# Layer 3 of a four-layer network: two of eight convolution chunks moved from TensorE to ScalarE and VectorE, and the second product split around the turning of the input

## The edit

Chunks 6 and 7 are no longer split and no longer convolved on TensorE. ScalarE writes the middle tap from the bank of the first product to `s`; VectorE adds the two outer taps with one scalar_tensor_tensor each, also from the bank, the second waiting for the first; ScalarE applies SiLU in place. The two outer-tap parts stand on VectorE behind `eight_bit_input` and ahead of `largest(b, 0)` and `lower_input`. `second_product` runs its chunks 0 to 3 ahead of `turn_input` and 4 to 7 behind it. On GpSimd all four pieces of `lower_results` stand ahead of the power, and ScalarE issues the first `upper_results` of the next pair later. Semaphore counts follow from CV = 6 chunks on TensorE and DV = 2 others.

```diff
@@ -1516,6 +1516,8 @@
         kept = sem("kept")
         hc_hi = sem("hc_hi")
         hc_lo = sem("hc_lo")
+        mid_ready = sem("mid_ready")
+        outer_ready = sem("outer_ready")
         put_ready = sem("put_ready")
         l2_done = sem("l2_done")
         l2_ready = sem("l2_ready")
@@ -1551,6 +1553,8 @@
 
         block = ctx.enter_context(nc.Block())
         CONSTS = 1
+        CV = HC - 2
+        DV = HC - CV
         YCOLS = (E // 2) * D
         PIECES = 4
 
@@ -1611,14 +1615,11 @@
                         lower_results(f, piece)
                 ahead = f is not None and not is_last(f)
                 if ahead:
-                    lower_results(f + 1, 0)
-                    lower_results(f + 1, 1)
+                    for piece in range(PIECES):
+                        lower_results(f + 1, piece)
                 if f is not None:
                     pool.wait_ge(ve_ready, f + 1)
                     nc.gpsimd.tensor_tensor(small[:, 1, :], small[:, 0, :], neghalf[:], ALU.pow).then_inc(rs_ready, 1)
-                if ahead:
-                    lower_results(f + 1, 2)
-                    lower_results(f + 1, 3)
 
             schedule(pool, body)
 
@@ -1633,14 +1634,24 @@
             def upper_hidden(b, c):
                 act.wait_ge(hc_done, HC * b + c + 1)
                 if c >= RING:
-                    act.wait_ge(cv_done, HC * b + c - RING + 1)
+                    act.wait_ge(cv_done, CV * b + c - RING + 1)
                 nc.scalar.copy(hc_part[:, 0, c % RING, :, 1:S + 1], bank[c % 2][:].rearrange("p (q n) -> p q n", q=Q)).then_inc(hc_hi, 1)
 
             def gate(b, c):
-                act.wait_ge(cv_done, HC * b + c + 1)
+                act.wait_ge(cv_done, CV * b + c + 1)
                 if not is_first(b):
                     act.wait_ge(q2_ready, HC * (b - 1) + c + 1)
                 nc.scalar.activation(s[:, c, :], bank[2 + c % 2][:], ACT.Silu, bias=conv[:, c, 3:4]).then_inc(s_ready, 1)
+
+            def middle_tap(b, c):
+                act.wait_ge(hc_done, HC * b + c + 1)
+                if not is_first(b):
+                    act.wait_ge(q2_ready, HC * (b - 1) + c + 1)
+                nc.scalar.activation(s[:, c, :], bank[c % 2][:], ACT.Copy, scale=conv[:, c, 1:2]).then_inc(mid_ready, 1)
+
+            def gate_outer(b, c):
+                act.wait_ge(outer_ready, 2 * (DV * b + c - CV) + 2)
+                nc.scalar.activation(s[:, c, :], s[:, c, :], ACT.Silu, bias=conv[:, c, 3:4]).then_inc(s_ready, 1)
 
             def eight_bit_hidden(b, c):
                 act.wait_ge(sr_ready, HC * b + c + 1)
@@ -1663,8 +1674,6 @@
                     for q in range(Q):
                         act.wait_ge(l2_done, Q * f + q + 1)
                         nc.scalar.copy(l2[:, q, :], bank[6 + q][:]).then_inc(l2_ready, 1)
-                if ahead:
-                    upper_results(f + 1, 0)
                 if b is not None:
                     upper_hidden(b, 2)
                 if f is not None:
@@ -1673,6 +1682,8 @@
                         nc.scalar.copy(x3t[:, k, :], bank[6 + k][:]).then_inc(x3t_ready, 1)
                 if o is not None:
                     eight_bit_hidden(o, 0)
+                if ahead:
+                    upper_results(f + 1, 0)
                 if b is not None:
                     gate(b, 0)
                 if o is not None:
@@ -1707,17 +1718,17 @@
                     nc.scalar.copy(x3_of(f).rearrange("p o n -> p (o n)"), all_of(x3)).then_inc(kept, 1)
                 if b is not None:
                     gate(b, 4)
-                    upper_hidden(b, 6)
+                    middle_tap(b, 6)
                     gate(b, 5)
-                    upper_hidden(b, 7)
+                    middle_tap(b, 7)
                 if f is not None:
                     dequantized_input(f)
                     for k in range(KD):
                         act.wait_ge(xt_done, KD * f + k + 1)
                         nc.scalar.copy(xh_part[:, 0, k, :], bank[6 + k][:]).then_inc(xhi_ready, 1)
                 if b is not None:
-                    gate(b, 6)
-                    gate(b, 7)
+                    gate_outer(b, 6)
+                    gate_outer(b, 7)
                 if o is not None:
 
                     for q in range(Q):
@@ -1740,9 +1751,18 @@
             dve.wait_ge(const_in, 16 * CONSTS)
 
             def lower_hidden(b, c):
-                dve.wait_ge(hc_hi, HC * b + c + 1)
+                dve.wait_ge(hc_hi, CV * b + c + 1)
                 nc.vector.tensor_tensor(hc_part[:, 1, c % RING, :, 1:S + 1], bank[c % 2][:].rearrange("p (q n) -> p q n", q=Q),
                                         hc_part[:, 0, c % RING, :, 1:S + 1].bitcast(F32), ALU.subtract).then_inc(hc_lo, 1)
+
+            def outer_taps(b, c):
+                sq = s[:, c, :].rearrange("p (q n) -> p q n", q=Q)
+                hq = bank[c % 2][:].rearrange("p (q n) -> p q n", q=Q)
+                at = DV * b + c - CV
+                dve.wait_ge(mid_ready, at + 1)
+                nc.vector.scalar_tensor_tensor(sq[:, :, 1:S], hq[:, :, 0:S - 1], conv[:, c, 0:1], sq[:, :, 1:S], ALU.mult, ALU.add).then_inc(outer_ready, 1)
+                dve.wait_ge(outer_ready, 2 * at + 1)
+                nc.vector.scalar_tensor_tensor(sq[:, :, 0:S - 1], hq[:, :, 1:S], conv[:, c, 2:3], sq[:, :, 0:S - 1], ALU.mult, ALU.add).then_inc(outer_ready, 1)
 
             def places_to_ones(f):
                 dve.wait_ge(pl_in, 64 * f + 64)
@@ -1901,10 +1921,10 @@
                 back(lower_hidden, 5)
                 front(center_and_scale)
                 front(normalize_and_shift)
-                back(lower_hidden, 6)
                 front(input_scale)
-                back(lower_hidden, 7)
                 front(eight_bit_input)
+                back(outer_taps, 6)
+                back(outer_taps, 7)
                 back(largest, 0)
                 front(lower_input)
                 back(largest, 1)
@@ -1922,7 +1942,9 @@
 
             def first_product(b, c):
                 if c >= 2:
-                    pe.wait_ge(hc_lo, HC * b + c - 1)
+                    pe.wait_ge(hc_lo, CV * b + c - 1)
+                elif c + 6 >= CV and not is_first(b):
+                    pe.wait_ge(outer_ready, 2 * (DV * (b - 1) + c + 6 - CV) + 2)
                 for part in range(2):
                     for k in range(KD):
                         m = mm(bank[c % 2][:], wq1[:, k * HID + c * P:k * HID + (c + 1) * P], xh_part[:, part, k, :], part == k == 0, part == 1 and k == KD - 1)
@@ -1931,11 +1953,11 @@
             def convolve(b, c):
                 if c >= 2:
                     pe.wait_ge(s_ready, HC * b + c - 1)
-                pe.wait_ge(hc_hi, HC * b + c + 1)
+                pe.wait_ge(hc_hi, CV * b + c + 1)
                 for tap in range(3):
                     for part in range(2):
                         mm(bank[2 + c % 2][:], taps[:, part, c, tap, :], hc_part[:, 0, c % RING, :, tap:tap + S], tap == part == 0, False)
-                pe.wait_ge(hc_lo, HC * b + c + 1)
+                pe.wait_ge(hc_lo, CV * b + c + 1)
                 for tap in range(3):
                     m = mm(bank[2 + c % 2][:], taps[:, 0, c, tap, :], hc_part[:, 1, c % RING, :, tap:tap + S], False, tap == 2)
                 m.then_inc(cv_done, 1)
@@ -1996,15 +2018,17 @@
                 pe.wait_ge(diag2_ready, b + 1)
                 mm(bank[5][:], ones[:], all_of(diag2), True, True).then_inc(rb2_done, 1)
 
-            def second_product(b):
-                pe.wait_ge(sr_ready, HC * b + HC)
-                for c in range(HC):
+            def second_product(b, half):
+                if half == 0:
+                    pe.wait_ge(sr_ready, HC * b + HC)
+                for c in range(half * HC // 2, (half + 1) * HC // 2):
                     pe.wait_ge(q2_ready, HC * b + c + 1)
                     for i in range(TILES):
 
                         m = mm(bank[4 + i // HT][:, i % HT * D:(i % HT + 1) * D], q2[:, c, i * P:(i + 1) * P], wq2[:, c * D:(c + 1) * D],
                                c == 0 and i % HT == 0, c == HC - 1 and i % HT == HT - 1)
-                m.then_inc(o_done, 1)
+                if half == 1:
+                    m.then_inc(o_done, 1)
 
             def body(o, b, f):
                 def tail(part, *args):
@@ -2028,9 +2052,11 @@
                 front(put_back, 1)
                 for c in range(HC):
                     if c == 6:
-                        tail(second_product)
+                        tail(second_product, 0)
                         front(turn_input)
-                    back(convolve, c)
+                        tail(second_product, 1)
+                    if c < CV:
+                        back(convolve, c)
                     if c == 0:
                         tail(spread_scale)
                     if c + 2 < HC:
```

## The program it belongs to

```python
h = bit_linear(x, w1)                       # 256 -> 1024, input quantized by token
h = depthwise_conv1d(h.transpose(0, 2, 1), conv_w, conv_b)   # 3 taps per channel, padding 1
h = h.transpose(0, 2, 1)
h = jax.nn.silu(h)
return bit_linear(h, w2)                    # 1024 -> 256, quantized by token's largest value
```

## The kernel as it stood

| what | value |
|---|---|
| median of three runs | 1432.25 us (1428.79 to 1438.39) |
| the profiled execution | 1429.34 us, span 1427.5 us |
| Layer 3, first to last instruction | about 1043 to 1427 us |
| one pass of layer 3 in the middle (turn of the input at 1162.78, 1203.97, 1245.16) | 41.19 us |
| TensorE busy in 1180 to 1220 | 37.56 of 40 us, granted clock 1.00 |
| VectorE busy in 1180 to 1220 | 34.60 of 40 us |
| ScalarE, GpSimd busy in 1180 to 1220 | 21.14 and 6.67 of 40 us |
| TensorE, convolution matmuls (L1919, bank<-hc_part,taps) | x576, 150.5 us busy |
| VectorE, lower part of a hidden chunk (L1744) | x64, mean 687 ns |
| VectorE, largest over three chunks (L1831) | x16, mean 1908 ns |
| GpSimd, lower results (L1605) | x32, mean 1515 ns |

### Profiler output for the unedited kernel

The page is one execution under the profiler, slowest core; times in us unless marked ns, Lnnn a source line. Parts: engine busy times, 40 slices in busy tenths (PEclk is TensorE's granted clock), DMA queues, the critical chain, the costliest instruction groups (busy, mean ns, idle before and its releaser), DMA issues. The chain is left out here.

```text
span 1427.5 us, 19524 instructions
## 1 busy us (share of the span) xinstructions
PE 1222.0 (86%) x6106; PEld 946.4 (66%) x6106; DVE 998.2 (70%) x1974; ACT 628.2 (44%) x1136; POOL 336.9 (24%) x282
## 2 busy tenths in 40 slices
PE   1889999999999999774478899999946899999995
PEld 1567676776767677552247778888945677777774
DVE  6778686969696967252957875555445798888785
ACT  2134344443434344431544355555633445555452
POOL 3130404041313231302244133333222111222000
PEclk9999999999999999876569999999977999999998
DMA  4322122212121202000121211110042222122100
GB/s 142 106 60 69 50 75 59 74 59 74 59 74 59 69 21 75 15 1 29 56 89 34 85 59 60 59 59 30 1 114 64 67 70 76 41 62 78 34 15 30
DMA packets 55591, 84.07 MB, mean 59 GB/s; under 512 B 13004, under 2 KB 45788, under 8 KB 51188
## 3 DMA queue, kind: packets, MB, share of 16 engines
q1 hardware_dynamic: 48608, 75.12, 17.2%
q10 hardware_dynamic: 6932, 8.30, 1.7%
HBM read 74.75 MB, written 8.65 MB: 58 GB/s over the span
## 5 line engine op out<-in xcount | busy, mean ns | idle before, releaser
L1444 DVE TENSOR_TENSOR hid_lo<-hid,hid_hi 128x512 fp32r<-128x512 f32 x128 | 93.4, 734 | 100.9 <-ACT hid_hi L1346 100.5
L1919 PE MATMUL bank<-hc_part,taps 128*128 128x512 f32 x576 | 150.5, 409 | 0.0
L1345 ACT ACTIVATE hid<-bank 128x512 f32<-128x512 f32 x128 | 76.5, 597 | 141.8 <-PE bank L1268 141.8
L1285 PE MATMUL bank<-w2hi,hid_hi 128*128 128x256 f32 x512 | 131.1, 288 | 4.3 <-ACT hid_hi L1346 4.3
L1285 PE MATMUL bank<-w2lo,hid_hi 128*128 128x256 f32 x512 | 129.7, 285 | 0.0
L1919 PEld LDWEIGHTS bank<-hc_part,taps 128*128 128x128 f32 x576 | 108.6, 193 | 26.7 <-ACT hc_part L1637 1.9
L413 ACT ACTIVATE hid<-bank 128x512 f32<-128x512 f32 x64 | 38.2, 596 | 189.3 <-PE bank L747 186.2
L747 PE MATMUL bank<-hg_part,wproj 128*128 128x512 f32 x384 | 113.9, 432 | 8.5 <-DVE hg_part L586 5.3
L1285 PEld LDWEIGHTS bank<-w2hi,hid_hi 128*128 128x128 f32 x512 | 98.8, 193 | 15.4 <-ACT hid_hi L1346 7.6
L747 PE MATMUL bank<-du_part,wfc 128*128 128x512 f32 x384 | 104.7, 413 | 1.2 <-DVE mean_r L603 1.2
L747 PE MATMUL bank<-xa_part,w 128*128 128x512 f32 x384 | 100.7, 401 | 4.5 <-DVE xa_part L723 4.2
(11 more groups left out here) (251 smaller groups left out, 2701.7 us busy)
## 6 DMA issues: line engine op xcount, KB each, us to landing
w1raw<-in_L_ffn_w SPq DMA_DIRECT2D x8, 1024.0 KB, 5.5
w2raw<-in_L_ffn_w SPq DMA_DIRECT2D x8, 1024.0 KB, 4.8
w1e<-in_L_ffn_w SPq DMA_DIRECT2D x8, 1024.0 KB, 4.8
w2e<-in_L_ffn_w SPq DMA_DIRECT2D x8, 1024.0 KB, 4.8
places_b<-places SPq DMA_DIRECT2D x32, 256.0 KB, 4.5
xc<-in_xp SPq DMA_DIRECT2D x32, 129.0 KB, 2.2
xu<-in_xp SPq DMA_DIRECT2D x32, 128.0 KB, 2.3
xd<-in_xp SPq DMA_DIRECT2D x32, 128.0 KB, 2.3
```

Source lines behind the costliest of these rows:

```text
L1285: nc.tensor.matmul(sums_of(place, i), hid_hi[:, g % 2, i * P:(i + 1) * P], wpart[:, c, :], start=c == 0 and i % 2 == 0 and wpart is w2hi, ...
L1345: nc.scalar.activation(hid[:, g % 2, :], bank[g % 2][:], ACT.Gelu_apprx_tanh)
L1444: nc.vector.tensor_tensor(hid_lo[:, g % 2, :], hid[:, g % 2, :], hid_hi[:, g % 2, :].bitcast(F32), ALU.subtract).then_inc(lo_ready, 1)
L1919: return nc.tensor.matmul(out, lhsT, rhs, start=start, stop=stop)
```

## A guess before measuring

VectorE's stretch up to the joined maximum was taken to set the middle passes. Gains of 1.2 us a pass (some 7 over six), 4 in the first and under 1 in the last made about 11: 1421 us, range 1408 to 1436.

## Measured

The kernel needs nearly the same time, 0.49% less.

| what | before | after |
|---|---|---|
| median of 18 runs each | 1432.78 us | 1426.82 us |
| range of the runs | 1424.63 to 1438.94 us | 1422.81 to 1432.16 us |
| ratio, with its 95% interval | | 0.9951 [0.9935, 0.9967] |
| span of the profiled execution | 1427.5 us | 1421.0 us |
| TensorE busy over the span | 1222.0 us | 1196.3 us |

What follows compares the result with a forecast made beforehand.

Steps and rivals of the forecast that it cites:

- the outer taps: VectorE's stretch: four added operations of 512 columns, 0.7 to 0.8 us each with the wait between taps, plus 3.0 us.
- two lower parts: VectorE's stretch up to the joined maximum: it loses two lower parts at 0.69 us, about 1.3 us.
- TensorE's saved time is not kept: Middle passes: most of 4.45 us from 18 removed matmuls is lost, as TensorE then waits for VectorE's joined maximum.
- The sum of one pass: Middle pass, VectorE's stretch up to the joined maximum: 0.9 us less, with the slack 1.2 us less.
- the centering: VectorE's four centering operations, 3.75 us beside GpSimd, should run alone with all GpSimd pieces ahead of the power: minus 2.1.
- minus 0.5 for a wait: VectorE ahead of the lower input: the wait of 0.49 us goes, as the outer taps fill it.
- 0.32 us of slack: Between the joined maximum's end on VectorE (1212.58) and TensorE turning it (1212.90): 0.32 us, counted as gained.
- Six equal passes: Gain of 1.2 us a pass counted over six passes: some 7 us.
- The first pass: First pass: without a tail VectorE has room, so most of the convolutions' time stays as gain: 4 us.
- The last pass: Last pass: taps and reductions on VectorE replace most of what TensorE saves: gain under 1 us.
- The clock as the way to the other side: TensorE's three waits around a pass end lose clock: 3 us in each of seven passes, 1442 us; slower-by-over-1% chance 0.12.

## Afterwards

### Why the forecast was right in the middle passes and too large in the sum

**The main cause.** The change is faster by half a per cent (1432.78 to 1426.82 us) because of a part of it that has nothing to do with the convolutions: with all of GpSimd's pieces ahead of the power, VectorE's four centering operations run alone and take 1.67 us instead of 3.75. With that order alone the kernel before took 1416.50 us (0.9872); with that order taken out of the change it took 1438.62 us (1.0052). So the convolutions on ScalarE and VectorE, with the split product, are a loss, of 10.3 us with the new order and of about 5.5 us with the old one (1438.62 against 1433.09 us of before, measured beside it). With the new order alone TensorE is busy for 38.76 of the 39.12 us of a pass and sets it. Moving the two convolutions frees TensorE, but the outer taps, less the two lower parts and the wait that go, lengthen VectorE's stretch from 17.32 to 18.42 us; then TensorE waits for VectorE again, and a pass takes 40.08 us. Clock drops and the last pass add the rest of the loss. The new order also shortens the building of `put` on VectorE from 2.43 to 1.41 us, but outside that stretch, where the pass hardly changed (21.79 us before, 21.65 after).

**TensorE's saved time is not kept: right.** The forecast said that VectorE's stretch up to the joined maximum would set the pass, because TensorE turned that maximum only 0.32 us after it was there. After the change TensorE, with 18 matmuls less, is busy for 34.97 us of a pass instead of 38.75. Of these 3.8 us, 2.7 became waiting (2.44 us in one wait before; 0.95, 2.21 and 1.94 us after) and only 1.1 shortened the pass. Leaving out VectorE's four outer taps, with TensorE's work untouched, shortened a pass from 40.08 to 37.81 us and the kernel to 1404.53 us, which shows that VectorE's stretch is the limit.

**The sum of one pass: right.** Forecast were minus 2.1 for the centering, minus 1.3 for two lower parts, minus 0.5 for a wait, plus 3.0 for the outer taps, and 0.32 of slack: 1.2 us less. Measured were minus 2.08 for the centering, plus 2.89 for the taps, the wait gone, and 0.98 us less in the whole stretch (19.40 to 18.42 us). Of the slack 0.17 us came back, as the turning still starts 0.15 us behind the maximum. A pass takes 40.08 instead of 41.19 us where the clock did not drop: 1.11 less.

**Centering beside GpSimd.** The kernel before showed its price without any experiment: in the first stretch of layer 3 of the kernel before, four centerings took 1.66 us and the four operations behind them 3.49 us, because there GpSimd began between the two. In the timeline of before:

```profile
1070.72 1.66 DVE L1792 SCALAR_TENSOR_TENSOR x3t<-x3t,mv,gamma 128x256 f32<-128x256 f32 x4
...
1072.04 2.87 POOL L1605 TENSOR_TENSOR yp<-y_all,yp 128x512 fp32r<-128x512 f32 x2
1072.49 3.49 DVE L1798 SCALAR_TENSOR_TENSOR x3t<-x3t,small,beta 128x256 f32<-128x256 f32 x4
```

The Trainium skill, page "SBUF — State Buffer", section "Who interferes with whom", says that a VectorE instruction with two inputs in SBUF contends with a GpSimd instruction that reads SBUF, and that one with a single such input outside the two-port modes does not. By that rule the trace agrees: both slowed groups read two SBUF tensors, while two products of `s` with a PSUM bank took 1.27 us beside GpSimd at 1219.36 in the kernel before, and 1.27 us away from it at 1221.16.

**Six equal passes: wrong.** The forecast multiplied 1.2 us by six and got 7; the trace gives 246.39 - 243.60 = 2.8 us. Three things were missed. In the sixth pass no pair is ahead of the front one, so GpSimd had nothing to do there before either, and the centering was already alone: that pass took 38.90 us before and takes 40.14 after, the bare price of the moved convolutions, 1.24 us. In three of the six passes TensorE's clock dropped after its waits: in two of them that cost 1.54 us each, in the third the next wait swallowed it. And one pass of before had held such a drop (42.73 us), which the change did not repeat there.

**The first pass: mis-sized.** Forecast were 4 us of gain, because most of the convolutions' time would stay there. From the first turning of the input to the first turning of the largest values it went from 50.38 to 48.08 us, 2.3 us. The order alone gave as much (47.84 us), and the change with the old order gave nothing (50.27 us), so moving the convolutions gained nothing here either. Eight first products and half a put-back took 3.78 and 3.11 us there at a granted clock of 0.54, after a wait of 3.73 us, where they had taken 2.04 and 2.08 at 1.00; in the kernel before, the 18 convolutions ahead of them had run slowly, 5.87 us instead of 4.45. Not forecast either was the front of the first pair, where the first turning came 2.95 us earlier. Its second normalizing step, which had run beside GpSimd, now ran alone, 1.67 us instead of 3.49, and TensorE's wait ahead of that turning shrank from 12.12 to 10.52 us. Another 1.16 us came from a put-back that the change does not touch (5.60 us instead of 6.76, at a granted clock of 0.71 instead of 0.55); why it was faster stays open.

**The last pass: wrong sign.** A gain under 1 us was forecast; it took 32.24 us instead of 30.93. TensorE's clock had fallen ahead of it, behind a wait of 2.11 us, and the first convolution, behind another of 2.98, ran at a granted clock of 0.50 (the 1.2 GHz level) and took 4.19 us instead of 2.37. Without these 1.8 us the pass would have gained some 0.5, by an estimate from these rows. With the 0.2 us that the part behind the last turning became longer, the five pieces make 2.95 + 2.30 + 2.79 - 1.31 - 0.23 = 6.5 us, the difference of the two spans. That the forecast time came within 6 us is in part luck: the 2.95 us at the start, which it did not count, made up for some of what the passes lost.

**The clock as the way to the other side: the mechanism was right, its size too large.** The forecast named it as the strongest rival, with 3 us in each of seven passes. Measured were 1.54 us in two of six passes, 1.8 us in the last, and 2.8 us in the first. With unused matmuls in TensorE's two new waits all six middle passes took 40.05 to 40.13 us at a granted clock of 1.00 in the one trace of that kernel, and the mean granted clock over all executions was 0.932, against 0.925 in the change and 0.933 in the kernel before. So the drops of the middle passes come with the waits. The Trainium skill, page "TensorE: Matmul & The Clock Gate", section "HAM oscillation — how this bites in real kernels", describes matmul bursts that start at the lower clock because of the waits between them; the trace agrees in part: the granted clock was 0.56 behind one wait, but 1.00 behind the same wait one pass later.

**What stays open.** Why the clock drops in the second, fourth and fifth of the six middle passes and not in each was not settled. The drops were counted in the fastest of 18 executions (mean granted clock 0.929, against 0.925 over all), so others probably hold more of them. The orders of GpSimd and of ScalarE were changed together in each run, so the gain was not divided between them. The split of the second product was not tried by itself. The times of the kernel with filled waits (1423.91 us) and of the change (1426.82 us) have overlapping intervals.

### What to carry to other kernels

Before work is moved off a full engine, ask at the point where two engines meet how early the other one was: here 0.32 us, so of 3.8 us less TensorE work a pass 2.7 us became waiting. When one edit also changes the order on another engine, run that part alone: here it was worth 16.6 us, and the moved work gave back 10 of them. Where the same operation has two lengths in one trace, look at what another engine does beside the longer one, and count the passes in which that is so.

### What the runs showed of the hardware that was not expected

TensorE's clock dropped at the start of the second and fourth of the six middle passes and not at that of the third and fifth, in one and the same instruction stream, though the waits of 2.21 and 1.94 us ahead of these starts were the same all four times. A scalar_tensor_tensor of 510 columns with one operand in PSUM took 0.74 to 0.75 us, and started 0.77 to 0.78 us behind the one before where it waited for that one's result, 0.67 us behind it where it did not.
